# Other work of a unit moved between its two score batches, and the weighted sums behind the second batch

### What does this kernel compute?

```python
h = concat([cls, patches(x) @ w.T + b]) + pos            # 730 tokens
h = concat([h, txt])                                     # 807 tokens x 192
q, k, v = split(layernorm(h) @ qkv_w.T + qkv_b)          # 12 heads of 16
h = h + (softmax(q @ k.T * 16**-0.5) @ v) @ proj_w.T + proj_b
Xn = l2_normalize(layernorm(h))
logits = Xn @ l2_normalize(slots)                        # 8 experts x 4 slots
D, C = softmax(logits, over tokens), softmax(logits, over slots)
X_tilde = D.T @ Xn
Y = C @ (gelu(X_tilde @ W_down + b_down) @ W_up + b_up)
h = h + Y
```

### Which lines change?

On TensorE a unit was: first score batch, weighted sums, second score batch, fills. It becomes: first score batch, fills, second score batch, weighted sums. The pieces of WITH_PV (lg, xtT) stay directly behind the weighted sums. ScalarE does a unit's copies and the guess between the two batches' exponentials where it did them behind both. VectorE collects at the end of a unit where it did so at its start. The table places several fills about one unit later, the third group's guess goes from units 20 and 0 to units 0 and 1, and all four of its divide steps go to unit 1.

```diff
--- before.py
+++ after.py
@@ -192,14 +192,14 @@
         FILLS = (
             (("conv", 2),), (("conv", 3),), (("conv", 4),), (("proj", 0), ("xnT", 0)), (("proj", 1), ("xnT", 1)),
             (("proj", 2), ("conv half", 5), ("proj", 3)), (("conv", 5), ("x2T", 0)), (("x2T", 1), ("conv", 6)),
-            (("v", 0), ("x2T", 2)), (("v", 1), ("x2T", 3)), (("xnT", 2), ("tok", 0), ("xnT", 3)), (("qk", 0),),
-            (("v", 2),), (("qk", 1), ("xt", 0)), (("hidden", 0), ("qk", 2)), (("cT", 0), ("qk", 3)),
-            (("yt", 0), ("qk", 4)), (("y", 0), ("v", 3), ("y", 1)), (("y", 2), ("qk", 5), ("y", 3)),
-            (("conv", 0),), (("conv", 1),))
+            (("v", 0), ("x2T", 2)), (("v", 1), ("x2T", 3)), (("xnT", 2),), (("xnT", 3), ("tok", 0), ("qk", 0)),
+            (("v", 2),), (("qk", 1),), (("xt", 0), ("qk", 2)), (("hidden", 0), ("qk", 3)),
+            (("cT", 0), ("qk", 4)), (("yt", 0), ("v", 3)), (("y", 0), ("qk", 5), ("y", 1)),
+            (("y", 2), ("conv", 0)), (("y", 3), ("conv", 1)))
         WITH_PV = {10: ("lg", 0), 13: ("xtT", 0)}
         A_FROM, C_FROM = 19, 3
         PREPARES = ("conv half", "conv", "xnT", "qk", "v")
-        in_unit = lambda u: ((WITH_PV[u],) if u in WITH_PV else ()) + FILLS[u]
+        in_unit = lambda u: FILLS[u] + ((WITH_PV[u],) if u in WITH_PV else ())
         AT = {fill: u for u in range(UNITS) for fill in in_unit(u)}
         rotated = lambda start: [fill for u in range(UNITS) for fill in in_unit((start + u) % UNITS)]
         a_order = [fill for fill in rotated(A_FROM) if fill[0] in PREPARES[1:]]
@@ -568,18 +568,18 @@
                         maxima(i + 1)
                     if live(following[0]):
                         scores(*following, 0, kr)
-                    if live(i):
-                        weigh(i, u)
-                    if u in WITH_PV and live(c_image(i, u)):
-                        finish(c_image(i, u), WITH_PV[u])
-                    if live(following[0]):
-                        scores(*following, 1, kr)
                     for fill in FILLS[u]:
                         if fill[0] in PREPARES:
                             if live(a_image(i, u)):
                                 prepare(a_image(i, u), fill)
                         elif live(c_image(i, u)):
                             finish(c_image(i, u), fill)
+                    if live(following[0]):
+                        scores(*following, 1, kr)
+                    if live(i):
+                        weigh(i, u)
+                    if u in WITH_PV and live(c_image(i, u)):
+                        finish(c_image(i, u), WITH_PV[u])
                     if i == B - 1 and not shifted and u == 2:
                         bounds()
 
@@ -628,15 +628,14 @@
                 nc.scalar.activation(x2T[:, hf, c0:c1], ps_c[0:96, 0:c1 - c0], ACT.Identity)\
                     .then_inc(sem["c_drained"], 1)
 
-            GUESS = ((7, 10), (17, 18), (20, 0))
-            GUESSED = lambda i, u: i if u >= NT - 1 else i - 1
+            GUESS = ((7, 10), (17, 18), (0, 1))
+            GUESSED = lambda i, u: i if u >= NT else i - 1
 
             def step(i, live, shifted):
                 for u in range(UNITS):
                     following = (i, u + 1) if u + 1 < UNITS else (i + 1, 0)
-                    for pair in range(2):
-                        if live(following[0]):
-                            exps(*following, pair)
+                    if live(following[0]):
+                        exps(*following, 0)
                     for kind, k in FILLS[u]:
                         if kind == "qk" and live(a_image(i, u)):
                             high_qk(a_image(i, u), k)
@@ -650,6 +649,8 @@
                         for part in range(2):
                             if u == GUESS[g][part] and live(GUESSED(i, u)):
                                 guess(GUESSED(i, u), g, part)
+                    if live(following[0]):
+                        exps(*following, 1)
 
 
             act.preload_act_table_set("natural_log_exp_and_others")
@@ -981,7 +982,7 @@
             NORM1 = (AT["conv", 3] + 1, AT["conv", 6] + 1)
             NORM2 = (AT["proj", 1] + 1, AT["proj", 3] + 1)
             WEIGHTS, GELU = AT["xtT", 0], AT["hidden", 0] + 1
-            DIVIDE = {11: (0, 0, 1), 12: (0, 2), 19: (1, 0, 1, 2), 1: (2, 0, 1), 2: (2, 2, 3)}
+            DIVIDE = {11: (0, 0, 1), 12: (0, 2), 19: (1, 0, 1, 2), 1: (2, 0, 1, 2, 3)}
             alive = [None]
             live_now = lambda n: alive[0](n)
 
@@ -990,11 +991,8 @@
                 for u in range(UNITS):
                     if live(i + 1) and shifted and u == UNITS - 1:
                         maxima(i + 1)
-                    if u in WITH_PV and live(c_image(i, u)):
-                        finish(c_image(i, u), WITH_PV[u])
-                    if u % NT == NT - 1 and live(i):
-                        collect(i, u // NT, 0)
-                        collect(i, u // NT, 1)
+                    if u == WEIGHTS and live(i - 1):
+                        weights(i - 1)
                     for fill in FILLS[u]:
                         if fill[0] in PREPARES[1:] and live(a_image(i, u)):
                             prepare(a_image(i, u), fill)
@@ -1012,11 +1010,14 @@
                     if u == C_FROM - 1:
                         assert step_count[0] in (0, PER["c_chain"]), step_count
                         step_count[0] = 0
+                    if u in WITH_PV and live(c_image(i, u)):
+                        finish(c_image(i, u), WITH_PV[u])
+                    if u % NT == NT - 1 and live(i):
+                        collect(i, u // NT, 0)
+                        collect(i, u // NT, 1)
                     if u in DIVIDE and live(i if u >= NT else i - 1):
                         for part in DIVIDE[u][1:]:
                             divide(i if u >= NT else i - 1, DIVIDE[u][0], part)
-                    if u == WEIGHTS and live(i - 1):
-                        weights(i - 1)
                     if u == GELU and live(i - 1):
                         gelu(i - 1, 1)
                         gelu(i - 1, 2)
```

### What did one profiled run look like?

The page is one execution under the profiler, slowest core; times in us unless marked ns, Lnnn a source line. Parts: engine busy times, 40 slices in busy tenths (PEclk is TensorE's granted clock), DMA queues, the critical chain, the costliest instruction groups (busy, mean ns, idle before and its releaser), DMA issues.

```text
span 3588.6 us, 61573 instructions
## 1 busy us (share of the span) xinstructions
PE 3287.6 (92%) x24456; PEld 1781.2 (50%) x24456; DVE 1753.7 (49%) x5418; ACT 2427.6 (68%) x3233; POOL 233.2 (6%) x325
## 2 busy tenths in 40 slices
PE   4999999999999999999999999999999999999985
PEld 3455555555545455545555545555455455545533
DVE  3244555554545544555554545544545454555534
ACT  0676677676677776676776777776676776676772
POOL 0000000000000000000000000000000000000000
PEclk7999999999999999999999999999999999999996
DMA  2333243333233223233333233323243333243220
GB/s 73 85 74 80 64 91 78 70 64 86 67 91 79 70 62 90 64 91 77 70 71 83 64 91 81 70 69 81 63 91 80 69 68 83 64 91 77 56 49 15
DMA packets 115390, 264.04 MB, mean 74 GB/s; under 512 B 24235, under 2 KB 53305, under 8 KB 115093
## 3 DMA queue, kind: packets, MB, share of 16 engines
q1 hardware_dynamic: 115092, 260.01, 31.9%
HBM read 160.60 MB, written 99.26 MB: 72 GB/s over the span
## 4 chain that ended last, share of the span: by engine, by line
PE 73%; DVE 15%; issue 5%; ACT 5%; DMA 0%; DVEq 0%; POOL 0%; SPq 0%; POOLq 0%; ACTq 0%
PE ps_o L518 21%; PE ps_s L502 16%; PE ps_a L414 8%; PE ps_c L433 5%; PE ps_a L391 4%; PE ps_a L421 4%; PE ps_a L397 3%; ACT probs L601 3%; PE ps_c L486 3%; PE ps_a L393 2%; PE ps_a L395 2%; PE ps_c L440 1%; DVE den L849 1%; PE ps_a L407 1%; DVE den L859 1%
## 5 line engine op out<-in xcount | busy, mean ns | idle before, releaser
L601 ACT ACTIVATE probs<-ps_s 115x808 f32<-115x808 f32 (+1 forms) x2688 | 2111.9, 841 | 731.1 <-PE ps_s L502 730.4
L518 PE MATMUL ps_o<-probs,v 115*17 115x404 f32 (+1 forms) x10752 | 1075.5, 515 | 3.2 <-ACT probs L601 1.5
L502 PE MATMUL ps_s<-Qs,Ks 48*115 48x404 f32 (+1 forms) x5376 | 873.8, 398 | 49.0 <-ACT probs L601 48.8
L502 PEld LDWEIGHTS ps_s<-Qs,Ks 48*115 48x115 f32 (+1 forms) x5376 | 392.4, 177 | 706.9 <-ACT probs L601 516.2
L518 PEld LDWEIGHTS ps_o<-probs,v 115*17 115x17 f32 (+1 forms) x10752 | 243.5, 97 | 515.6 <-issue 470.0
L414 PE MATMUL ps_a<-xnT,w_qk_sb 96*128 96x404 f32 x768 | 321.6, 543 | 5.8 <-DVE parts L734 4.1
L722 DVE TENSOR_TENSOR h<-ps_a,pos_sb 108x192 f32<-108x192 f32 (+1 forms) x224 | 78.5, 350 | 502.0 <-PE ps_a L397 493.8
L618 ACT ACTIVATE parts<-ps_a,b_qk_sb 128x404 fp32r<-128x404 f32 x192 | 114.7, 597 | 276.6 <-PE ps_a L414 275.1
L734 DVE SCALAR_TENSOR_TENSOR parts<-ps_a,b_qk_sb,parts 128x404 fp32r<-128x404 f32 x192 | 122.6, 639 | 316.7 <-ACT parts L618 316.7
L391 PE MATMUL ps_a<-w_conv_sb,xa_sb 128*108 128x192 f32 (+1 forms) x896 | 198.7, 345 | 35.7 <-DVE h L722 24.5
L433 PE MATMUL ps_c<-w_p_sb,oT 128*117 128x192 f32 x896 | 179.7, 342 | 51.6 <-DVE oT L870 49.0
(11 more groups left out here) (135 smaller groups left out, 3070.7 us busy)
## 6 DMA issues: line engine op xcount, KB each, us to landing
scr_parts<-parts SPq DMA_DIRECT2D x96, 808.0 KB, 3.3
Qs<-scr_parts SPq DMA_DIRECT2D x576, 101.0 KB, 3.7
Ks<-scr_parts SPq DMA_DIRECT2D x576, 101.0 KB, 5.0
xa_sb<-in_x SPq DMA_DIRECT2D x32, 756.0 KB, 4.6
out<-y SPq DMA_DIRECT2D x32, 486.0 KB
xb_sb<-in_x SPq DMA_DIRECT2D x64, 189.0 KB, 5.2
out<-y SPq DMA_DIRECT2D x32, 60.8 KB
h<-in_txt SPq DMA_DIRECT2D x32, 31.5 KB
```

The source lines that it names most:

```text
L502: last = mm(ps_s[0:m, hf, r, 0:HF], Ks[64 * r:64 * r + kr, buf, pair, TS * tile:TS * tile + m], Qs[64 * r:64 * r + kr, buf, pair, hf * HF: ...
L518: last = mm(ps_o[32 * j:32 * j + HD + 1, hf, 0:HF], v[0:m, b % 2, tile, 4 * g + j], probs[0:m, (b + unit) % 2, j, hf * HF:hf * HF + HF], s ...
L601: nc.scalar.activation(probs[0:m, (b + unit) % 2, 2 * pair:2 * pair + 2, hf * HF:hf * HF + HF], ps_s[0:m, hf, :, 0:HF], ACT.Exp).then_inc( ...
```

### How fast was the old version?

| what | value |
| --- | --- |
| device time, median of 3 runs (lowest to highest) | 3593.68 us (3586.16 to 3598.04) |
| the profiled execution: its time, and its span | 3590.42 us, 3588.6 us |
| TensorE matmul busy | 3287.6 us (92%) |
| ScalarE busy | 2427.6 us (68%) |
| VectorE busy | 1753.7 us (49%) |
| granted TensorE clock, mean; in one image, 1509.60 to 1615.50 us | 0.964; 1.00 |
| TensorE busy in that image of 105.90 us | 99.53 us |
| TensorE waiting for `hm` before yt (L482), `max_diag` before tok (L453) | 82.9 us and 31.9 us, 32 times each |
| one weighted-sum step of a unit (L518), one score batch (L502) | 1.55 us, 0.62 us |
| exponentials of one batch (L601), both halves | 1.58 us |
| start of an undisturbed first batch, start of its exponentials | 1611.51 us, 1611.98 us |
| the four steps of `divide` in the third group (L856, L859, L864, L870) | 0.97, 1.00, 1.04, 1.00 us |
| one conv fill, from its first matmul to the next score batch | 2.14 us (1609.37 to 1611.51 us) |

### What was expected?

TensorE was taken to set the steady time, with only its waits changing: 1.4 + 1.06 - 0.9, about 1.5 us an image, 47 us over 31 images from 3593.7 us, little taken off, gave 3548 us, range 3525 to 3582 us.

### What happened to the run time?

New time over old: 0.9845, so faster.

The changed kernel takes 3536.12 us (median of 4 runs, 3533.03 to 3540.45), the kernel before in the same comparison 3589.99 us: a ratio of 0.9845, 95% interval 0.9826 to 0.9864, so 54 us less. The profiled execution's span went from 3588.6 to 3534.9 us.

What follows compares the result with a forecast made beforehand.

Steps and rivals of the forecast that it cites:

- The wait before proj: TensorE's 49.0 us wait before proj for the last divide step should vanish, 1.4 to 1.6 us an image.
- The Ln: Moved from unit 20 to unit 0, behind the first batch's exponentials and beside a conv, it fits: 1.06 us gained.
- the exchange of fills and weighted sums is by itself neutral: Both orders give ScalarE about 1.5 us or more between two score batches; its exponentials need 1.58 us.
- The new wait in unit 10: Only an xnT piece of 0.51 us stays between its score batches, so the second ends later: costs 0.9 us.
- The waits before yt and tok: They keep the same work in front of them and stay, 2.6 and 1.0 us.
- only its own waits can be won or lost: In steady images TensorE, busy 99.5 of 105.9 us, sets the time; no matmul is added or removed.
- The start and the end: The start and the end of the program hardly change; no size was given.
- The strongest way to a slower time: Six qk copies an image ahead of the second exponentials, all exposed: 3.6 us, about 3659 us; slower at all 0.09.

Runs made afterwards that it cites:

- one variant: The changed kernel with yt directly behind the weighted sums of unit 17 and y0 behind qk5: 3516.17 us, ratio 0.9749 to the kernel before.

### Why was the prediction right in size, and what it left out?

The main cause of the 54 us has two parts, and neither gives the time alone. First, two waits of TensorE ended: the one before proj for the last divide step, and the one for exponentials held up by the Ln of the denominators. Second, in the exchanged order of fills and weighted sums TensorE's clock gave back only a part of what this won.

The first part is read from images whose granted clock is 1.00 throughout (an image is the distance from its first proj matmul to the next one's). The kernel before takes 105.95 us for such an image. With the last divide steps moved alone, or the Ln moved alone, in the old order, it takes 104.56 us: 1.39 us for either wait. With the clock at 1.00 in every steady image, after another piece (yt, the experts' last matmuls ahead of y) was moved so that TensorE no longer waits for it, both moves together took the mean image from 104.57 to 101.76 us. And the changed kernel with two divide steps put back took 0.9988 of the time before, its gain gone.

The second part is read from the slow stretches: stretches at half clock (1.2 GHz of 2.4), 3.4 to 13.7 us long, one in many of the images. The same two moves in the old order ended both waits and still took 1.0035 of the time before, as the time at half clock rose from 3.5 to 11.8 us an image. The changed kernel, with the exchange and the fills moved with it, has 5.1 us and took 0.9845. The exchange without the two moves was not run.

From image to image, over the 28 steady ones, the changed kernel gains about 2.35 us at the full clock (105.95 to an estimated 103.6) and gives 0.55 us back to its slow stretches, which cost 107.59 - 105.95 = 1.64 us an image before and 105.80 - 103.6 = 2.2 us after. The net is 1.79 us an image.

Point by point:

- The wait before proj, to vanish with the divide steps a unit earlier (predicted 1.4 to 1.6 us an image): right. It fell from 49.0 us in 31 times to a single one of 7.8 us, and was worth 1.39 us an image.
- The Ln, moved to where ScalarE does not idle ahead of it (predicted 1.06 us): the mechanism was right and the term was too small. It was worth 1.39 us, since the idle times in the profile's brackets leave out part of the delay. From the starts in the trace before it could have been read: the weighted sums started at 1596.42 us and take 1.48 us, so the score batch was due at 1597.90 and began at 1598.84; the conv behind it began 1.10 us later, in place of 0.56.

```profile
1596.42 1.65 PE L518 MATMUL ps_o<-probs,v 115*17 115x404 f32 x16
...
1599.94 0.74 PE L391 MATMUL ps_a<-w_conv_sb,xa_sb 128*108 128x192 f32 x3
```

- That the exchange of fills and weighted sums is by itself neutral: wrong, in both directions. It costs the new waits of the next point, 1.43 us an image, and against the old order with the same two moves it has 6.7 us less half clock an image; the mean image is 105.80 us with it and 108.30 without.
- The new wait in unit 10, with only an xnT piece between the two score batches (predicted 0.9 us): right, 0.95 us. A second one in unit 7 of 0.48 us was not seen. The x2T copy and the Ln of the first group both stand between the two batches' exponentials there.
- Two small waits went that were not in the sum: 0.25 us before y1, now that qk5 lies between y0 and y1, and 0.43 us at a score batch in unit 18. Together this makes 1.39 + 1.39 - 0.95 - 0.48 + 0.25 + 0.43 = 2.0 of the 2.35 us; the rest was not traced.
- The waits before yt and tok keep their length (82.9 and 31.9 us before, 82.8 and 31.6 after): right. What they do was missed.
- The step that failed is the one that took an image at the full clock for the steady state, with "only its own waits can be won or lost". The table of the kernel before already showed a mean clock of 0.964 beside the 1.00 of the one image read. In the trace before, 17 of the 28 steady images hold a half-clock stretch, in the changed kernel 28 of 28, and each begins between 0.9 us ahead of the end of the 2.6 us wait before yt and 2.1 us behind it. With yt moved one unit later, so that this wait ended, the kernel before lost all of them and took 3504.58 us, 0.9706 of its time. By the page "TensorE: Matmul & The Clock Gate" of the Trainium skill, section "What's actually happening", "the default state is throttled, and activity releases the throttle". The traces agree in direction: with the wait the clock fell at it, and without it the steady images of that kernel kept 1.00.
- The start and the end were to change hardly: 3.6 us went ahead of the first proj, 6.5 in the first image and 3.9 in the tail, and 10.4 us came back in the last two images at a lower clock.
- The strongest way to a slower time, copies of qk ahead of the second exponentials, did not come: no wait at a score batch behind a qk copy shows in the image read. A way that the prediction did not name was real. The same two shifts made in the old order of scores, weighted sums and fills took away 2.8 us of waits an image, and the 11.8 us of half clock an image made that kernel 0.35% slower than before.

So the predicted 3548 us was near the measured 3536 us, and in part by luck: 1.5 us an image over 31 images was meant at the full clock, and the 1.8 us measured is 2.35 less 0.55, two misses that partly cancel. The same way of adding up waits gave 3500 us for the two moves in the old order, where a loss to the clock of 20 us was allowed for, and that kernel took 3614 us.

What stays open: why the half clock is 5.1 us an image in the exchanged order and 11.8 us in the old order with the same two moves, a difference that decides the outcome. That the wait before yt brings these stretches is shown for the kernel before and for the old order with both moves, where they went with it; what sets how long each lasts, and in which images it comes, is not. It isn't the work that follows alone: the changed kernel and its variant with two divide steps back have the same work behind yt and hold 5.1 and 6.6 us an image.

### What carries over to other kernels?

Before summing waits, read the granted clock for each repetition of the steady state, not of one: where it is below 1.00 in some, the wait in front of the slow stretch may cost more than its length, and is worth trying first. Here yt moved by one unit brought 2.9% of the time (107.59 to 104.57 us an image) though an image at the full clock became only 1.4 us shorter (105.95 to 104.59) by ending a wait of 2.6 us, and only then did the moves of the Ln and of the divide steps pay in full (another 2.2%). A saving elsewhere can be given back by the clock, so take a change's worth from its time with the clock, and judge its mechanism by images at the same clock. The page "Perfetto Trace Analysis" of the Trainium skill, section "Optimization Strategy", advises to find the gaps on the engine that matters and the semaphore each waits on; that found both waits here, and the runs add that gaps have different prices.

### What did the runs show of the hardware that was not expected?

In the steady images of all nine traces each half-clock stretch stood at a TensorE wait of 2.6 us (before yt) or of 1.84 us (before y1 in one variant): it began between 0.9 us ahead of the wait's end and 2.2 us behind it. At the waits of 0.95 us before tok, up to 0.84 us before y1 and 1.38 us before proj none was seen. The same 2.6 us wait did not always bring one: it did in 17 of 28 images in the kernel before, in 16 with only the divide steps moved, in 15 with only the Ln moved, in 28 with both, in 28 of the changed kernel and in 27 of it with two divide steps put back. The stretches lasted 3.4 to 13.7 us, and at half clock a step of weighted sums took 2.9 us in place of 1.55. Ending a wait elsewhere in the image changed their number and length, with the wait before yt itself the same. So moving the divide steps, which ends 1.4 us of waits an image, shortened the mean image by 2.2 us in the new order and lengthened it by 0.01 us in the old one.
